# Attention block: column maxima of the scores taken by VectorE in turned 32x32 blocks

## The diff under test

The copy by ScalarE and the two-bank maximum are gone. VectorE reduces each score bank by itself with `apply_transpose`: each 32x32 block is turned and reduced over the 32 keys that were its partitions, which gives for each bank 16 numbers on 128 partitions (tops). TensorE brings them to all partitions in a field of 128 columns with one matmul of `fence` (0 or -3e38) and four of `route`; VectorE reduces that field to eight numbers (mcol). The subtraction becomes sixteen matmuls of 64 rows and 64 columns, alternately in the lower and upper 64 rows of the array, one bank each; the two banks' semaphores are set by the last two. `route` and `fence` are built once in the first part.

```diff
@@ -44,6 +44,8 @@
 ESTART = EW - S
 PAD = S - 1 - M
 NU = 2 * S - P
+WAYS = 2
+FAR = -3.0e38
 LN_EPS = 1e-5
 Q_EPS = 1e-5
 SCALE = 1.0 / math.sqrt(HD)
...
@@ -163,8 +165,10 @@
         shift = sb("shift", [P, 2, CH], F32)
         neghalf = sb("neghalf", [P, 2 * CH], F32)
 
-        mx = sb("mx", [P, COLS], BF16)
-        mcol = sb("mcol", [P, 2, G], BF16)
+        route = sb("route", [P, 4, P], BF16)
+        fence = sb("fence", [P, COLS // 32, KH, 4], BF16)
+        tops = sb("tops", [P, 2, KH, COLS // 32], BF16)
+        mcol = sb("mcol", [P, 2, COLS // 32 // WAYS], BF16)
         own = sb("own", [P, 4, D], F32)
 
         obd_flat = own[:, :, :].rearrange("p s n -> p (s n)")
...
@@ -552,6 +557,12 @@
             nc.gpsimd.memset(v["qbd"][:, :, :, :, :].rearrange("p s g h c -> p (s g h c)").bitcast(F32), 0.0).then_inc(zero_q, 1)
             nc.gpsimd.memset(v["qrel"][:, :, :, :].rearrange("p h j c -> p (h j c)").bitcast(F32), 0.0).then_inc(zero_q, 1)
             inverse_deviation(0)
+            nc.gpsimd.memset(v["fence"][:, :, :, :].rearrange("p j k a -> p (j k a)"), FAR).then_inc(fence_ready, 1)
+            pool.wait_ge(fence_ready, 1)
+            for r in range(4):
+                own = v["fence"][32 * r:32 * r + 32, :, :, :].rearrange("p (g w) k a -> p w g (k a)", w=WAYS)
+                nc.gpsimd.memset(own[:, r % WAYS, :, :], 0.0).then_inc(fence_ready, 1)
+            pool.wait_ge(fence_ready, 5)
             nc.gpsimd.memset(pick[0:64, :], 0.0).then_inc(pick_zero, 1)
             pool.wait_ge(pick_zero, 1)
             for row in (0, 32):
...
@@ -721,6 +732,9 @@
                     dve.wait_ge(ident_ready, 1)
                     nc.vector.tensor_copy(identb[:, :], identf[:, :])
                     nc.vector.tensor_scalar(negid[:, :], identf[:, :], -1.0, None, ALU.mult)
+                    for a in range(4):
+                        nc.vector.tensor_copy(v["route"][:, a, :].rearrange("p (r c) -> p r c", c=32),
+                                              identf[:, 32 * a:32 * a + 32].rearrange("p (o c) -> p o c", o=1).to_broadcast([P, 4, 32]))
                     nc.vector.tensor_reduce(hmask[:, :], identf[:, :].rearrange("p (q h) -> p h q", h=HH), X_AXIS, ALU.add)
                 if c == 0:
                     dve.wait_ge(pad_in, 32)
...
@@ -856,8 +872,8 @@
         q_in = v["q_in"]
         qrel_in, by_q_ready = v["qrel_in"], v["by_q_ready"]
         rest_ready, rest_added = sem("rest_ready"), sem("rest_added")
-        half_ready, half_copied = sem("half_ready"), sem("half_copied")
-        scores_ready, max_ready, maxT_ready = sem("scores_ready"), sem("max_ready"), sem("maxT_ready")
+        half_ready, scores_ready = sem("half_ready"), sem("scores_ready")
+        tops_ready, routed = sem("tops_ready"), sem("routed")
         mcol_ready = sem("mcol_ready")
         shifted0, shifted, exp0_ready, hi0_ready = sem("shifted0"), sem("shifted"), sem("exp0_ready"), sem("hi0_ready")
         pool_hi_ready = sem("pool_hi_ready")
...
@@ -972,12 +988,11 @@
                         pool.wait_ge(qrel_in, (su + 1) * (16 * NDMA))
                         pool.wait_ge(scores_ready, 8 * (su - 1) + 2 * x + 2)
 
-                        pool.wait_ge(maxT_ready, n + 1)
+                        pool.wait_ge(routed, n + 1)
                         half_pair(nc, v, x, half)
                     if unit(qb, k - 1):
 
                         if n + 1 < ALL:
-                            pool.wait_ge(half_copied, n + 2)
                             pool.wait_ge(scores_ready, n + 2)
                         low_part(*unit(qb, k - 1))
                     for steps, stage in (((25, 25), add_high), ((27, 27), add_low), ((29, 33), normalize)):
...
@@ -1095,6 +1110,15 @@
                                                start=False, stop=(q == Q0 - 1), skip_group_check=True)
                     ins.then_inc((half_ready, scores_ready)[kh], 1)
 
+            def spread_maxima(k):
+
+                nc.tensor.matmul(ps_m, identb[:, :], fence[:, :, :, :].rearrange("p j k a -> p (j k a)"),
+                                 start=True, stop=False, skip_group_check=True)
+                for a in range(4):
+                    ins = nc.tensor.matmul(ps_m.rearrange("p (j k a) -> p k j a", k=KH, a=4)[:, :, :, a], route[:, a, :],
+                                           tops[:, k % 2, :, :], start=False, stop=(a == 3), skip_group_check=True)
+                ins.then_inc(routed, 1)
+
             def pv(qb, k):
 
                 n = UNITS * qb + k
...
@@ -1193,22 +1217,22 @@
                     if n == 2:
                         down_part(nc, v, ps_r[:, :], (2, 3), None)
                         add_bias(nc, v, ps_r[:, :], 0).then_inc(rest_ready, 1)
-                    pe.wait_ge(max_ready, n + 1)
+                    pe.wait_ge(tops_ready, n + 1)
                     wait(pe, mcol_ready, n)
-                    for g in range(G):
-                        ins = nc.tensor.transpose(ps_tb[:, g, :], mx[:, P * g:P * g + P], identb[:, :])
-                    ins.then_inc(maxT_ready, 1)
+                    spread_maxima(k)
                     if k < UNITS - 1:
                         scores(qb, k + 1)
                     elif not last:
                         scores(qb + 1, 0)
                     pe.wait_ge(mcol_ready, n + 1)
-                    for kh in range(KH):
-                        for g in range(G):
-                            ins = nc.tensor.matmul(ps_s[:, k % 2, kh, P * g:P * g + P],
-                                                   mcol[:, k % 2, g:g + 1].to_broadcast([P, P]), negid[:, :],
-                                                   start=False, stop=(g == G - 1), skip_group_check=True)
-                        ins.then_inc((shifted0, shifted)[kh], 1)
+                    for g in range(2 * G):
+                        for kh in range(KH):
+                            rows = slice(64 * kh, 64 * kh + 64)
+                            ins = nc.tensor.matmul(ps_s[:, k % 2, kh, 64 * g:64 * g + 64],
+                                                   mcol[rows, k % 2, g:g + 1].to_broadcast([64, P]), negid[rows, rows],
+                                                   start=False, stop=(g == 2 * G - 1), skip_group_check=True)
+                            if g == 2 * G - 1:
+                                ins.then_inc((shifted0, shifted)[kh], 1)
                     if unit(qb, k - 2):
                         pv(*unit(qb, k - 2))
                     relative_step(qb, k)
...
@@ -1230,14 +1254,6 @@
 
         @block.scalar
         def _(act):
-            def copy_half(qb, k):
-
-                n = UNITS * qb + k
-                act.wait_ge(half_ready, n + 1)
-
-                wait(act, max_ready, n)
-                nc.scalar.activation(s0[:, :], ps_s[:, k % 2, 0, :], ACT.Copy).then_inc(half_copied, 1)
-
             def move_relative(qb, bg, half):
 
                 done = 2 * (BG * qb + bg) + half + 1
...
@@ -1289,10 +1305,6 @@
                         exponentials(*unit(qb, k - 1))
                     if unit(qb, k - 1):
                         high_part(*unit(qb, k - 1), 0)
-                    if k < UNITS - 1:
-                        copy_half(qb, k + 1)
-                    elif not last:
-                        copy_half(qb + 1, 0)
                     rel = relative_of(qb, k, 13)
                     if rel:
                         move_relative(*rel)
...
@@ -1300,7 +1312,6 @@
                         high_part(*unit(qb, k - 1), 1)
 
             act.wait_ge(nat_out[0], 64)
-            copy_half(0, 0)
             loop(act, body)
 
             exponentials(NQB - 1, UNITS - 1)
...
@@ -1314,9 +1325,11 @@
             def maximum(qb, k):
 
                 n = UNITS * qb + k
-                dve.wait_ge(half_copied, n + 1)
-                dve.wait_ge(scores_ready, n + 1)
-                nc.vector.tensor_tensor(mx[:, :], s0[:, :], ps_s[:, k % 2, 1, :], ALU.max).then_inc(max_ready, 1)
+                for kh in range(KH):
+                    dve.wait_ge((half_ready, scores_ready)[kh], n + 1)
+                    ins = nc.vector.tensor_reduce(tops[:, k % 2, kh, :], ps_s[:, k % 2, kh, :].rearrange("p (j c) -> p j c", c=32),
+                                                  X_AXIS, ALU.max, apply_transpose=True)
+                ins.then_inc(tops_ready, 1)
 
             def low_part(qb, k):
                 dve.wait_ge(hi0_ready, UNITS * qb + k + 1)
...
@@ -1357,10 +1370,10 @@
                 for k in range(UNITS):
                     n = UNITS * qb + k
 
-                    dve.wait_ge(maxT_ready, n + 1)
+                    dve.wait_ge(routed, n + 1)
 
                     wait(dve, shifted, n - 1)
-                    nc.vector.tensor_reduce(mcol[:, k % 2, :], ps_tb, X_AXIS, ALU.max).then_inc(mcol_ready, 1)
+                    nc.vector.tensor_reduce(mcol[:, k % 2, :], ps_m.rearrange("p (g n) -> p g n", n=8 * WAYS), X_AXIS, ALU.max).then_inc(mcol_ready, 1)
```

(13 more changed lines are left out.)

## The computation

```python
def _L0_attn_ref(x, Wq, bq, Wk, bk, Wv, bv, Wo, bo, rel_k, rel_v):
    ...
    idx = jnp.clip(r[None, :] - r[:, None], -M, M) + M
    rpk = rel_k[idx]
    rpv = rel_v[idx]
    content = jnp.einsum('bhqd,bhkd->bhqk', q, k)
    relative = jnp.einsum('bhqd,qkd->bhqk', q, rpk)
    scores = (content + relative) / jnp.sqrt(jnp.float32(hd))
    w = jax.nn.softmax(scores, axis=-1)
    out = jnp.einsum('bhqk,bhkd->bhqd', w, v) + jnp.einsum('bhqk,qkd->bhqd', w, rpv)
...
xn = _layernorm(x, axis=-1)
x = x + _L0_attn_ref(xn, ...) + _L0_ffn_ref(xn, ...)
```

## Baseline

| | before |
|---|---|
| time, median of 3 (lowest, highest) | 433.1 us (430.88, 433.53) |
| the profiled execution, span | 431.2 us |
| busy: PE / DVE / ACT / POOL | 394.2 / 387.9 / 379.8 / 333.3 us |
| ACT copy of the first bank, L1239 | x128, 649 ns each |
| DVE larger of the two, L1319 | x128, 678 ns each |
| PE transposes, L1199 | x512, 222 ns each |
| DVE mcol, L1363 | x128, 687 ns each; 18.5 us idle before them |
| PE subtraction, L1208 | x1024, 220 ns each |
| DVE low part, L1323 | x128, 689 ns each; 3.8 us idle before them |
| granted TensorE clock, mean | 0.995 |

### Its profile

How to read it: one execution, slowest core, us unless ns; L and a number is a source line. 1 busy time by engine, 2 the same in 40 slices (tenths; PEclk the granted TensorE clock), 3 DMA queues, 4 the chain that set the end, 5 groups by cost and what they waited for, 6 DMA issues and landing times.

```text
span 431.2 us, 24610 instructions
## 1 busy us (share of the span) xinstructions
PE 394.2 (91%) x10334; PEld 329.1 (76%) x10334; DVE 387.9 (90%) x690; ACT 379.8 (88%) x751; POOL 333.3 (77%) x410
## 2 busy tenths in 40 slices
PE   0899999787999999999999999999999989998975
PEld 0355555676888888888889888888888888887765
DVE  5988988677899899999999999999999989999896
ACT  2798898388999999999999999999999999998830
POOL 8668768438686888888898989888888878887670
PEclk9999999899999999999999999999999999999999
DMA  6665745933312425526262426252443523453597
GB/s 138 169 195 141 112 95 135 204 94 89 69 36 67 77 61 90 105 44 110 43 120 52 91 52 91 65 78 63 83 84 61 102 42 72 76 99 68 103 227 202
DMA packets 154070, 42.09 MB, mean 98 GB/s; under 512 B 117824, under 2 KB 151144, under 8 KB 153832
## 3 DMA queue, kind: packets, MB, share of 16 engines
q1 hardware_dynamic: 142736, 37.89, 43.2%
q10 hardware_dynamic: 11224, 2.62, 3.0%
HBM read 21.09 MB, written 16.27 MB: 87 GB/s over the span
## 4 chain that ended last, share of the span: by engine, by line
PE 68%; DVE 4%; SPq 4%; issue 3%; ACT 1%; DMA 1%; POOL 1%; DVEq 0%; ACTq 0%; POOLq 0%
PE ps_s L1093 13%; PE ps_s L1208 13%; PE ps_s L1088 12%; PE ps_o L1110 12%; PE ps_t L1199 10%; PE ps_r L1136 7%; SPq L226 3%; DVE mx L1319 1%; SPq L208 1%; DVE mcol L1363 1%; PE ps_s L1183 1%; DMA y_dram<-big 1%; ACT big L1283 1%; POOL big L945 1%; DVE xr L1405 1%
## 5 line engine op out<-in xcount | busy, mean ns | idle before, releaser
L945 POOL TENSOR_TENSOR big<-p,big 128x512 f16<-128x512 f32 x128 | 148.2, 1158 | 53.3 <-ACT big L1283 50.2
L1363 DVE TENSOR_REDUCE mcol<-ps_t 128x4 bf16<-128x512 bf16 x128 | 87.9, 687 | 18.5 <-PE ps_t L1199 17.1
L1093 PE MATMUL ps_s<-by_q_room,e 96*128 96x64 f16 x2048 | 103.5, 192 | 0.9 <-issue 0.9
L1088 PE MATMUL ps_s<-qbd,kst 96*128 96x128 f16 x1024 | 99.6, 219 | 2.9 <-PEq L319 2.5
L1239 ACT ACTIVATE xr<-ps_s 128x512 bf16<-128x512 f32 x128 | 83.0, 649 | 13.3 <-PE ps_s L1093 12.7
L1323 DVE TENSOR_TENSOR big<-ps_y,big 128x512 f16<-128x512 f32 x128 | 88.2, 689 | 3.8 <-ACT big L1283 2.7
L1319 DVE TENSOR_TENSOR mx<-xr,ps_s 128x512 bf16<-128x512 bf16 x128 | 86.7, 678 | 1.2 <-ACT xr L1239 1.1
L1093 PEld LDWEIGHTS ps_s<-by_q_room,e 96*128 96x128 f16 x2048 | 85.5, 97 | 1.3 <-issue 1.3
L1283 ACT ACTIVATE big<-ps_y 128x512 f16<-128x512 f32 x128 | 83.1, 649 | 2.5 <-DMA y_dram<-big 2.4
L292 POOL COPY by_q_room<-qrel 96x256 uint32<-96x256 uint32 x128 | 78.4, 629 | 8.0 <-DMA qrel<-qr_dram 4.9
L1261 ACT ACTIVATE ps_y<-ps_s 128x512 f32<-128x512 f32 x128 | 82.1, 642 | 1.9 <-DVE big L1323 1.7
(11 more groups left out here) (135 smaller groups left out, 498.0 us busy)
## 6 DMA issues: line engine op xcount, KB each, us to landing
rel_dram<-xr SPq DMA_DIRECT2D x30, 256.0 KB, 2.5
xr<-rel_dram SPq DMA_DIRECT2D x60, 128.0 KB, 3.7
kst<-big SPq DMA_DIRECT2D x48, 64.0 KB, 2.0
qrel<-qr_dram SPq DMA_DIRECT2D x192, 16.0 KB
qbd<-q_dram SPq DMA_DIRECT2D x192, 16.0 KB
y_dram<-big SPq DMA_DIRECT2D x4, 512.0 KB, 3.8
big<-y_dram SPq DMA_DIRECT2D x4, 512.0 KB, 6.6
attT<-relv_dram SPq DMA_DIRECT2D x1, 1536.0 KB, 6.5
```

The costliest lines, as they stand in the source:

```text
L945: nc.gpsimd.tensor_tensor(probs[:, k // 8, 1, 1, k % 8, :], p32[:, k % 2, 1, :], probs[:, k // 8, 0, 1, k % 8, :], ALU.subtract).then_inc( ...
L1088: nc.tensor.matmul(bank[:, P * g:P * g + P], kst[:, g, S * k + P * kh:S * k + P * kh + P], rhs, start=(g == 0), stop=False, skip_group_che ...
L1093: ins = nc.tensor.matmul(bank.rearrange("p (h q j) -> p h q j", q=Q0, j=J)[:, :, q, :], e4[:, first:first + P], rhs.rearrange("p (h j) -> ...
L1363: nc.vector.tensor_reduce(mcol[:, k % 2, :], ps_tb, X_AXIS, ALU.max).then_inc(mcol_ready, 1)
```

## A guess before measuring

The prediction took VectorE to bound the 128-unit loop after the change: 0.2 + 0.6 + 1.2 + 0.55 = 2.55 us a unit against 2.45, so +0.1 us x 128, about +12 us, giving 443 us, range 432 to 462.

## Timing with the edit

The kernel now needs 6.5% more time.

| | before | after |
|---|---|---|
| time, median (lowest, highest) | 433.1 us (430.88, 433.53) | 458.71 us (458.34, 460.6) |
| ratio to before, 95% interval | | 1.0654 [1.0566, 1.0742] |
| profiled execution, span | 431.2 us | 456.8 us |
| start of one mcol reduction to the next, mean of 127 / median | 2.584 / 2.48 us | 2.764 / 2.62 us |
| last start of mcol to the end | 20.6 us | 21.9 us |

The change costs 25.6 us. The loop carries 22.8 of them: from the first to the last start of mcol are 328.2 us before and 351.0 after.

A forecast was written before the change was run, and what follows sets the result against it.

The forecast's parts named there:

- ScalarE sets the pace before, and its relief is worth nothing after: Loop: ScalarE's five instructions, about 2.4 us a unit, set VectorE's pace; removing one leaves about 1.9, no longer the limit.
- VectorE's sum, 2.55 us a unit against 2.45: VectorE per unit: mcol 0.2, low part 0.6, two reductions 1.2, further piece with its wait for TensorE 0.55 us.
- a turned reduction costs as a plain one, with one chance in ten that it costs as much as the one plain transpose, 1.2 us: VectorE's two turned reductions: 0.6 us each; at the transpose's 1176 ns the loop loses 1 us a unit, above 550 us.
- TensorE's saving, at most 0.25 us a unit, is off the path: TensorE in the loop: the change saves it at most 0.25 us a unit, which was counted as off the path.

## Afterwards

### Why the prediction was right in direction and too small in size

**The outcome's main cause.** The kernel lost 25.6 us (433.1 to 458.7). Most of it comes from TensorE's number of instructions, not from their work: 85 matmuls in a unit in place of 76, each with a weight load, come to 170 instructions, and these arrive at some 63 in a microsecond. Where they are missing TensorE stands still: 29 times for 17.0 us between 100 and 400 us, each time at the same place of a block of 256 instructions, against 17 times and 8.9 us before. With the new maxima kept and the subtraction put back into eight matmuls the kernel took 441.8 us with 3.8 us of such standstills, so 16 to 17 of the 25.6 us hang on those eight. The other way round, the old kernel with nothing changed but its subtraction cut into sixteen matmuls over the same columns took 451.8 us, 18 more than the old kernel beside it, with 22.5 us of standstills. The rest is 9.6 us (441.8 against 432.2 for the kernel before on the same chip). It goes with VectorE's longer unit: the median one is 2.58 us in place of 2.48.

**Step: ScalarE sets the pace before, and its relief is worth nothing after.** The second half is right. In the new kernel ScalarE idles 91.9 us in all before the first exponentials of the units, and giving it a fifth 512-column instruction a unit, which nobody waits for, left the time at 459.6 us against 458.7. The first half isn't shown. It rests on one place, where VectorE's low part started as ScalarE's high part ended. Over the loop VectorE's longest waits before were for TensorE (columns: us in total, times, longest, between 100 and 400 us), and the chain of work that ended last ran mostly through TensorE:

```profile
DVE mcol L1363 <- PE ps_t L1199: 11.2, 21, 1.2
DVE big L1323 <- ACT big L1283: 2.7, 2, 2.5
...
PE 68%; DVE 4%; SPq 4%; issue 3%; ACT 1%; DMA 1%; POOL 1%; DVEq 0%; ACTq 0%; POOLq 0%
```

No run relieved ScalarE alone in the old kernel.

**Step: VectorE's sum, 2.55 us a unit against 2.45** (mcol 0.2, low part 0.6, two reductions 1.2, the further piece with its wait 0.55). Right. With the standstills mostly out of the way (new maxima, old subtraction) a unit of VectorE is 0.21 + 0.60 + 1.23 + 0.51 = 2.55 us by its steps in the timeline, and 2.58 in the median of all, against 2.48 before. That this kernel's 441.8 us are so near to the 443 foreseen is in part luck: the longer median unit would be about 12 us over the loop, but only 5.9 lie between the first and the last start of mcol (334.1 us against 328.2), where the standstills, 3.8 us, are fewer than the 8.9 of the kernel before; the rest of the 9.6 us lies ahead of the loop and behind it.

**Step: a turned reduction costs as a plain one, with one chance in ten that it costs as much as the one plain transpose, 1.2 us.** It took 689 ns, a plain reduction of 512 columns 687 ns. The Trainium skill's page "Vector Engine (DVE) Microarchitecture Reference", section "The reshape front-end and per-opcode configuration", says that the 32x32 transpose is pipelined to one element a cycle in each lane; the trace agrees in so far as turning added nothing to the reduction. That transpose of 512 columns in the kernel before, 1176 ns, was no guide to it. It reads and writes in strides; what made it slower was not tested.

**Step: "TensorE's saving, at most 0.25 us a unit, is off the path".** This is the step that failed: the sum put TensorE's part at nothing. The saving in work is real: the subtraction's sixteen matmuls take 0.34 us from start to the next product (321.78 to 322.12), the eight took 0.55 in the median. But the prediction counted TensorE's microseconds and not its instructions. Before, 152 of them (76 weight loads, 76 matmuls) in the median unit of 2.48 us are 61 in a microsecond, just within the supply, with 8.9 us of standstills in 300 us. They were there to be seen: the prediction took its 2.45 us from one undisturbed unit, and the mean one was 2.584. The new unit at VectorE's pace of 2.6 us asks for 170/2.6 = 65, above it, and the standstills doubled to 17.0 us. Where VectorE was freed as well, by leaving out one of its two reductions, 170 in 2.71 us were all that came, 63 in a microsecond: the time was 453.2 us with VectorE at only 2.0 us of work a unit. So the kernel after has two limits of nearly the same height, VectorE at 2.6 us and the instructions at 2.7 us, and whoever took away one alone would be held by the other: taking 0.6 us a unit off VectorE gave 5.5 us, taking eight matmuls off TensorE 12 (from the relative-value product) or 17 (from the subtraction), and in both of these last TensorE still waited for VectorE, 68.7 and 41.1 us between 100 and 400 us.

**The 64-row halves.** They are not the cause. The new kernel with its sixteen matmuls over all 128 rows took 1.0623 [1.0537, 1.0709] times the kernel before, with the halves 1.0654 [1.0566, 1.0742]. Its subtraction took 0.59 us a unit in the median where the halves took 0.34, and that made no difference either.

**The granted clock.** It is not the main cause. Its mean fell from 0.995 to 0.979 with the change, but the old kernel with its subtraction split lost its 18 us at 0.994.

**What stays open.** The two ways to take eight matmuls out differ by 5 us (441.8 with the old subtraction, 446.8 with fewer relative-value matmuls) with equal counts and nearly equal standstills (3.8 and 4.4 us). A small part of it may be the granted clock, which between 82 and 110 us was 0.98 in the first and 0.85 in the second (0.86 after, 1.00 before), TensorE running for some of it at 1.2 GHz in place of 2.4. What TensorE had done just before does not tell them apart: it was busy for 18.29 and 18.28 of the 22 us ahead of that stretch. The first twelve units took 34.4 us in the first and 36.0 in the second, so that this stretch holds at most 1.6 us; most of the rest is a median unit of 2.61 in place of 2.58 us, whose cause was not looked for. Nor was it tested what lengthens or shortens the round of 4 us in which a packet of instructions is started, moved and used.

### What to carry to other kernels

Count an engine's instructions beside its busy time: cutting a matmul in two that run at once in halves of the array lowered the work here (0.55 to 0.34 us a unit) and doubled what had to be fetched for it. When TensorE's work is made of small matmuls, compare instructions per microsecond (weight loads and matmuls each) before and after, and look among the waits for one on "issue" that comes back at a fixed count of instructions and in no fixed product. Between engines that are all near full, a relief on one is worth what the next limit leaves, and that limit may be none of the engines.

### What the runs showed of the hardware that was not expected

- TensorE's instructions came in packets of 16.4 KB, 256 instructions, at best about one in 4 us. In the kernel with only one of its two turned reductions TensorE stood still after every 126 pairs of weight load and matmul in the stretch shown, for 0.41 and 0.67 us, and the median distance between its standstills over 0.25 us was 4.15 us (100 to 400 us); in the kernel after it was 8.2 us, two packets. The Trainium skill's page "Runtime: NRT & Kernel Launch", section "Instruction fetch mechanics", states the same block, 256 instructions in 16 KiB, and calls the cost of crossing a boundary "mostly hidden". With the new maxima and eight subtraction matmuls the trace agrees, 8 standstills in 300 us. With more instructions it doesn't, and the measurement decides: 18 us for 1024 further matmuls in the old kernel (451.75 against 433.67).
- The packets came one after the other: in the kernel with only one turned reduction the next one started 1.3 us after the block before it had begun, took 1.2 us, and its instructions ran no earlier than 1.2 us after it had landed, 1.4 us in the median of the blocks waited for (medians between 100 and 400 us). In the six other profiles used, blocks waited for began 1.4 to 1.5 us after the landing too.
- Cutting a 128-column matmul into two of 64 cost TensorE hardly any time of its own: the kernel before's subtraction went from 0.55 to 0.57 us and its median unit from 2.48 to 2.52 us with eight matmuls more. Nearly the whole price lay in the standstills. Sixteen pieces of 64 rows and 64 columns, alternately in the two halves of the array, took 0.34 us, against 0.59 for sixteen over all 128 rows.
- A turned reduction of 512 fp32 columns from PSUM took 689 ns, its step from start to start 0.61 us; a plain one of 512 bf16 columns from PSUM took 687 ns.
